# New instruction orders for eight graphs per core, with the cap taken as a minimum and identity products near the end

## What was changed

The four lists are replaced. PE's new list has 14 more products of the identity with itself, `keep`, eight of them before and after the first two `qk` steps, one later in the start, and five after `sumsT` 5; their results are not read. VectorE's conversion of the gate's bias, `gate_rows`, moves from between `max` 5 and `sum0` 2 to after `max` 1. GpSimd's `norm`, `x_res` and `clip` steps have new places. The buffer `ds` grows from two to four rows of one number per head: the sums go to rows 0 and 2, row 3 holds the bound, and `cap` becomes a minimum over rows 2 and 3, written to row 1. ScalarE reads rows 0 and 1.

```diff
@@ -67,82 +67,85 @@
...
     "PE": [
...
-        ("warm", 6, 7), ("warm", 7, 7), ("warm", 8, 7), ("warm", 9, 7), ("warm", 10, 7), ("qk", 0, 0), ("qk", 1, 1),
-        ("qk", 2, 2), ("qk", 3, 3), ("qk", 4, 1), ("qk", 5, 2), ("s", 0, 0, 1), ("s", 1, 2, 3), ("qk", 6, 4),
...
-        ("pv0", 6, 5), ("qwT", 3, 3), ("sumsT", 2, 4), ("h", 4, 6), ("pT", 14, 3), ("pT", 15, 0), ("f", 6, 5),
-        ("v", 7, 7), ("gate", 3, 0), ("x1T", 5, 4), ("gate", 4, 1), ("wb", 3, 3, 4, 5), ("qwT", 4, 7), ("h", 5, 6),
-        ("pv0", 7, 7), ("pv1", 3, 3), ("x1T", 6, 6), ("f", 7, 7), ("wb", 4, 2, 3, 4), ("sumsT", 3, 6), ("h", 6, 5),
-        ("gate", 5, 7), ("qwT", 5, 2), ("x1T", 7, 3), ("pv1", 4, 4), ("h", 7, 3), ("wb", 5, 4, 5, 6), ("qwT", 6, 0),
-        ("sumsT", 4, 2), ("pv1", 5, 0), ("wb", 6, 4, 5, 6), ("qwT", 7, 3), ("sumsT", 5, 0), ("pv1", 6, 3),
-        ("wb", 7, 4, 5, 6), ("sumsT", 6, 3), ("pv1", 7, 4), ("gate", 6, 6), ("sumsT", 7, 4), ("gate", 7, 0),
+        ("warm", 6, 7), ("warm", 7, 7), ("warm", 8, 7), ("warm", 9, 7), ("warm", 10, 7), ("keep", 0, 7),
+        ("keep", 1, 7), ("keep", 2, 7), ("qk", 0, 0), ("qk", 1, 1), ("keep", 3, 7), ("keep", 4, 7), ("keep", 5, 7),
+        ("keep", 6, 7), ("keep", 7, 7), ("qk", 2, 0), ("qk", 3, 1), ("qk", 4, 0), ("qk", 5, 2), ("keep", 8, 1),
+        ("qk", 6, 0), ("qk", 7, 2), ("s", 0, 0, 1), ("s", 1, 3, 4), ("qk", 8, 5), ("qk", 9, 0), ("qk", 10, 1),
+        ("v", 0, 6), ("qk", 11, 2), ("v", 1, 3), ("pT", 0, 2), ("pT", 1, 1), ("v", 2, 6), ("s", 2, 1, 2),
...
+        ("gate", 2, 2), ("wb", 2, 5, 6, 7), ("pT", 14, 3), ("h", 3, 1), ("x1T", 4, 3), ("pv1", 2, 5), ("pT", 15, 1),
+        ("h", 4, 3), ("sumsT", 2, 5), ("x1T", 5, 1), ("pv0", 6, 4), ("pv0", 7, 0), ("qwT", 3, 6), ("gate", 3, 7),
+        ("f", 6, 4), ("f", 7, 0), ("h", 5, 1), ("wb", 3, 3, 4, 5), ("qwT", 4, 6), ("gate", 4, 2), ("x1T", 6, 0),
+        ("pv1", 3, 3), ("wb", 4, 4, 5, 6), ("h", 6, 0), ("sumsT", 3, 3), ("gate", 5, 1), ("qwT", 5, 4), ("x1T", 7, 0),
+        ("pv1", 4, 5), ("h", 7, 0), ("wb", 5, 3, 4, 5), ("sumsT", 4, 7), ("qwT", 6, 6), ("pv1", 5, 6),
+        ("wb", 6, 3, 4, 5), ("sumsT", 5, 6), ("keep", 9, 0), ("qwT", 7, 0), ("pv1", 6, 3), ("wb", 7, 4, 5, 7),
+        ("gate", 6, 0), ("sumsT", 6, 5), ("pv1", 7, 3), ("keep", 10, 6), ("keep", 11, 6), ("keep", 12, 6),
+        ("keep", 13, 6), ("sumsT", 7, 3), ("gate", 7, 1),
...
     "ACT": [
-        ("xhi", 0), ("whi", 0), ("xhi", 1), ("whi", 1), ("whi", 2), ("whi", 3), ("whi", 4), ("qkout", 0), ("whi", 5),
-        ("qkout", 1), ("qkout", 2), ("xhi", 2), ("qkout", 3), ("xhi", 3), ("qkout", 4), ("qkout", 5), ("neg", 0),
...
+        ("xhi", 0), ("whi", 0), ("xhi", 1), ("whi", 1), ("qkout", 0), ("whi", 2), ("whi", 3), ("whi", 4),
+        ("qkout", 1), ("whi", 5), ("qkout", 2), ("xhi", 2), ("qkout", 3), ("xhi", 3), ("qkout", 4), ("neg", 0),
...
     "DVE": [
-        ("xlo", 0), ("wlo", 0), ("xlo", 1), ("wlo", 1), ("wlo", 2), ("wlo", 3), ("wlo", 4), ("wlo", 5), ("mask", 0),
-        ("wlo", 6), ("max", 0), ("mask", 1), ("max", 1), ("vout", 0), ("wabs", 0), ("rden0", 0), ("rden0", 1),
-        ("vout", 1), ("wlo", 7), ("mask", 2), ("clo", 0), ("mask", 3), ("max", 2), ("clo", 1), ("max", 3),
-        ("sum0", 0), ("rden0", 2), ("stats0", 0), ("wlo", 8), ("mv0", 0), ("sum0", 1), ("vout", 2), ("rden0", 3),
-        ("vout", 3), ("stats0", 1), ("mv0", 1), ("mask", 4), ("x1lo", 0), ("max", 4), ("mask", 5), ("clo", 2),
-        ("x1lo", 1), ("clo", 3), ("max", 5), ("gate_rows", 0), ("sum0", 2), ("wlo", 9), ("ds", 0), ("stats0", 2),
-        ("vout", 4), ("mv0", 2), ("rden0", 4), ("cap", 0), ("sum0", 3), ("rden0", 5), ("hb", 0), ("ds", 1),
-        ("cap", 1), ("hb", 1), ("stats0", 3), ("e", 0), ("mask", 6), ("x1lo", 2), ("mv0", 3), ("mask", 7), ("clo", 4),
...
-        ("mv1", 2), ("x1lo", 7), ("mixb", 3), ("ds", 6), ("sum1", 3), ("cap", 6), ("stats1", 3), ("e", 5),
-        ("rden1", 4), ("mv1", 3), ("f_raw", 4), ("ds", 7), ("cap", 7), ("hb", 7), ("e", 6), ("rden1", 5), ("mixa", 4),
-        ("f_raw", 5), ("mixb", 4), ("sum1", 4), ("e", 7), ("rden1", 6), ("mixa", 5), ("f_raw", 6), ("mixb", 5),
-        ("ex", 6), ("stats1", 4), ("mixa", 6), ("mv1", 4), ("sum1", 5), ("rden1", 7), ("mixb", 6), ("f_raw", 7),
-        ("stats1", 5), ("ex", 7), ("mv1", 5), ("sum1", 6), ("mixa", 7), ("stats1", 6), ("mixb", 7), ("mv1", 6),
-        ("sum1", 7), ("stats1", 7), ("mv1", 7), ("out", 7),
+        ("wlo", 0), ("xlo", 0), ("xlo", 1), ("wlo", 1), ("wlo", 2), ("wlo", 3), ("wlo", 4), ("wlo", 5), ("mask", 0),
+        ("max", 0), ("wlo", 6), ("rden0", 0), ("mask", 1), ("max", 1), ("gate_rows", 0), ("vout", 0), ("mask", 2),
+        ("wabs", 0), ("wlo", 7), ("max", 2), ("rden0", 1), ("clo", 0), ("mask", 3), ("vout", 1), ("max", 3),
+        ("sum0", 0), ("vout", 2), ("rden0", 2), ("stats0", 0), ("mv0", 0), ("vout", 3), ("wlo", 8), ("rden0", 3),
+        ("vout", 4), ("clo", 1), ("mask", 4), ("x1lo", 0), ("clo", 2), ("mask", 5), ("sum0", 1), ("max", 4),
+        ("wlo", 9), ("stats0", 1), ("max", 5), ("mv0", 1), ("sum0", 2), ("ds", 0), ("rden0", 4), ("cap", 0),
+        ("stats0", 2), ("x1lo", 1), ("hb", 0), ("mv0", 2), ("vout", 5), ("ds", 1), ("hb", 1), ("cap", 1), ("x1lo", 2),
...
+        ("x1lo", 7), ("mixa", 3), ("cap", 6), ("mixb", 3), ("sum1", 3), ("stats1", 3), ("e", 5), ("rden1", 4),
+        ("mv1", 3), ("f_raw", 4), ("ds", 7), ("hb", 7), ("cap", 7), ("e", 6), ("mixa", 4), ("rden1", 5), ("mixb", 4),
+        ("f_raw", 5), ("sum1", 4), ("stats1", 4), ("e", 7), ("mixa", 5), ("rden1", 6), ("mv1", 4), ("mixb", 5),
+        ("f_raw", 6), ("sum1", 5), ("ex", 6), ("stats1", 5), ("mixa", 6), ("rden1", 7), ("mv1", 5), ("f_raw", 7),
+        ("mixb", 6), ("ex", 7), ("sum1", 6), ("mixa", 7), ("stats1", 6), ("mixb", 7), ("mv1", 6), ("sum1", 7),
+        ("stats1", 7), ("mv1", 7), ("out", 7),
...
     "POOL": [
-        ("heads", 0), ("xlo", 2), ("xlo", 3), ("norm", 0), ("norm", 1), ("xlo", 4), ("xlo", 5), ("x_res", 0),
-        ("x_res", 1), ("consts", 0), ("norm", 2), ("rstd0", 0), ("norm", 3), ("rstd0", 1), ("xlo", 6), ("clip", 0),
-        ("xlo", 7), ("clip", 1), ("prod", 0), ("norm", 4), ("prod", 1), ("qwlo", 0), ("rstd0", 2), ("norm", 5),
-        ("rows", 0), ("qwlo", 1), ("rows", 1), ("hq", 0), ("hq", 1), ("x_res", 2), ("rstd0", 3), ("prod", 2),
...
+        ("heads", 0), ("xlo", 2), ("xlo", 3), ("norm", 0), ("xlo", 4), ("x_res", 0), ("xlo", 5), ("clip", 0),
+        ("norm", 1), ("norm", 2), ("rstd0", 0), ("clip", 1), ("norm", 3), ("xlo", 6), ("x_res", 1), ("x_res", 2),
+        ("consts", 0), ("xlo", 7), ("prod", 0), ("rstd0", 1), ("qwlo", 0), ("rstd0", 2), ("norm", 4), ("prod", 1),
+        ("rows", 0), ("qwlo", 1), ("x_res", 3), ("hq", 0), ("rows", 1), ("norm", 5), ("prod", 2), ("hq", 1),
...
@@ -250,7 +253,8 @@
         h = sb("h", [P, H_PLACES, D])
         sumsT = sb("sumsT", [P, D + P])
         prod = sb("prod", [P, 2, H1, HD1 + 1])
-        ds = sb("ds", [P, 2, H1])
+
+        ds = sb("ds", [P, 4, H1])
         rw = sb("rw", [P, 2, 2, H1])
 
         q_hot = sb("q_hot", [P, 2, THIRDS, D // THIRDS + 1])
@@ -788,7 +792,7 @@
                                        scale=STEEP).then_inc(s_qwhi, 1)
                     if not_seen(s_qwlo, k - 1):
                         act.wait_ge(s_qwlo, k - 1)
-                    act.activation(rw[:, k % 2], ds[:], ACT.Exp, scale=STEEP).then_inc(s_rw, 1)
+                    act.activation(rw[:, k % 2], ds[:, 0:2, :], ACT.Exp, scale=STEEP).then_inc(s_rw, 1)
                 elif name == "qwTo":
 
                     if not_seen(pe["wb"], k - 1):
@@ -937,12 +941,15 @@
                         dve.wait_ge(s_rw, k)
                     if not_seen(s_prod, k + 1):
                         dve.wait_ge(s_prod, k + 1)
-                    dve.tensor_reduce(ds[:].rearrange("p a h -> p (a h)"),
-                                      prod[:].rearrange("p a h e -> p (a h) e"), AX_X, ALU.add).then_inc(s_ds, 1)
+                    dve.tensor_reduce(ds[:, 0:3:2, :], prod[:], AX_X, ALU.add).then_inc(s_ds, 1)
                 elif name == "cap":
                     if not_seen(s_ds, k + 1):
                         dve.wait_ge(s_ds, k + 1)
-                    dve.tensor_scalar(ds[:, 1, :], ds[:, 1, :], CAP, None, ALU.min).then_inc(s_cap, 1)
+                    if k == 0:
+                        if not_seen(s_shift, 4):
+                            dve.wait_ge(s_shift, 4)
+                    dve.tensor_reduce(ds[:, 1, :], ds[:, 2:4, :].rearrange("p a h -> p h a"), AX_X,
+                                      ALU.min).then_inc(s_cap, 1)
                 elif name == "hb":
                     if k == 0:
                         if not_seen(s_b1, 1):
@@ -1100,6 +1107,7 @@
                     if not_seen(s_shift, 2):
                         pool.wait_ge(s_shift, 2)
                     pool.tensor_scalar(prod[:, :, :, HD1], ds_shift[:], 1.0, None, ALU.mult).then_inc(s_shift, 1)
+                    pool.memset(ds[:, 3, :], CAP).then_inc(s_shift, 1)
 
```

(42 more changed lines are left out.)

## What the kernel has to compute

```python
# layer 0: attention with 6 heads of 64 over the graph's neighbours
q, k, v = (_heads(x @ W + b) for W, b in ((Wq, bq), (Wk, bk), (Wv, bv)))
scores = jnp.einsum('bhqd,bhkd->bhqk', q, k) / np.sqrt(64) + jnp.where(adj, 0.0, NEG)[:, None]
x = _layernorm(x + merge(softmax(scores) @ v) @ Wf + bf)
# layer 1: graph attention with 12 heads of 32
h = jnp.einsum('bnd,ade->bane', x, W)
attn = tanh(h) @ w_src + swapaxes(tanh(h) @ w_dst, 2, 3)
attn = jnp.where(attn >= 0, attn, 0.2 * attn)
attn = softmax(jnp.where(adj[:, None], attn, -999.0))
feat = elu(merge(attn @ h + b))
gate = sigmoid(x @ H_w.T + H_b)
x = _layernorm(x + gate * feat + (1.0 - gate) * x)
```

## Where the time went without the edit

| what | before |
| --- | --- |
| time, median of 3 runs | 149.12 us |
| the profiled execution, its own time | 148.89 us |
| its span, slowest core (all cores 144.9 to 147.3) | 147.3 us |
| PE busy | 128.6 us (87%) |
| VectorE (DVE) busy | 100.9 us (69%) |
| ScalarE (ACT) busy | 89.7 us (61%) |
| GpSimd (POOL) busy | 80.2 us (54%) |

### Profiler output for the unedited kernel

How to read it: one execution, slowest core, us unless ns; L and a number is a source line. 1 busy time by engine, 2 the same in 40 slices (tenths; PEclk the granted TensorE clock), 3 DMA queues, 4 the chain that set the end, 5 groups by cost and what they waited for, 6 DMA issues and landing times.

```text
span 147.3 us, 3931 instructions; the slowest of 8 cores (144.9 to 147.3 us)
## 1 busy us (share of the span) xinstructions
PE 128.6 (87%) x1254; PEld 117.0 (79%) x1254; DVE 100.9 (69%) x185; ACT 89.7 (61%) x268; POOL 80.2 (54%) x114
## 2 busy tenths in 40 slices
PE   4869899989979997999999999999999996598800
PEld 4769799979979896999889988989978984376700
DVE  2443293706794689756468777975989989959991
ACT  4439639965997759418324975778346747642461
POOL 5301203895055804197582789078388897790241
PEclk9999999999999999999999999999999999959985
DMA  4999999800000000000000000000000100200042
GB/s 117 215 290 286 295 326 333 289 22 2 0 0 0 4 0 2 4 0 0 0 4 0 0 7 2 0 4 0 0 0 7 53 7 0 109 4 0 0 160 107
DMA packets 4195, 9.76 MB, mean 66 GB/s; under 512 B 464, under 2 KB 2256, under 8 KB 4176
## 3 DMA queue, kind: packets, MB, share of 16 engines
q1 hardware_dynamic: 4176, 9.52, 20.7%
HBM read 7.95 MB, written 1.57 MB: 65 GB/s over the span
## 4 chain that ended last, share of the span: by engine, by line
PE 59%; DVE 12%; issue 12%; ACT 5%; DMA 5%; POOL 3%; SPq 1%; POOLq 0%; DVEq 0%; ACTq 0%
PE banks L484 34%; DMA weights<-wqk 5%; PE banks L530 4%; PE banks L553 4%; PE banks L628 4%; PE banks L633 3%; PE banks L540 3%; ACT probs L706 3%; DVE weights L979 2%; PE banks L614 2%; PE banks L572 2%; POOL probs L1125 2%; DVE gate_rows L860 1%; PE banks L642 1%; DVE neg_max L898 1%
## 5 line engine op out<-in xcount | busy, mean ns | idle before, releaser
L1125 POOL TENSOR_TENSOR probs<-probs,rden 128x768 f32<-128x768 f32 x8 | 11.8, 1471 | 19.3 <-DVE rden L905 19.3
L706 ACT ACTIVATE probs<-masked,neg_max 128x128 f32<-128x128 f32 x48 | 18.6, 390 | 3.0 <-DVE neg_max L898 3.0
L1136 POOL TENSOR_TENSOR prod<-th,const 128x768 f32<-128x768 f32 x8 | 14.7, 1843 | 6.9 <-ACT th L749 6.7
L484 PE MATMUL banks<-xT,w_q 128*128 128x256 f32 x108 | 15.2, 286 | 2.6 <-DVE w_q L849 0.9
L484 PEld LDWEIGHTS banks<-xT,w_q 128*128 128x128 f32 x108 | 13.5, 189 | 3.4 <-issue 3.3
L887 DVE TENSOR_TENSOR masked<-banks,neg 128x768 f32<-128x768 f32 x8 | 7.6, 949 | 11.9 <-PE banks L530 11.9
L484 PE MATMUL banks<-xT,w_k 128*128 128x256 f32 x108 | 14.7, 282 | 1.1 <-DVE x_res L917 1.1
L1073 POOL TENSOR_TENSOR rstd<-mv,minus_half 128x1 f32<-128x1 f32 x16 | 8.8, 548 | 11.2 <-DVE mv L1044 8.4
L484 PEld LDWEIGHTS banks<-xT,w_k 128*128 128x128 f32 x108 | 13.5, 189 | 1.5 <-issue 1.5
L484 PE MATMUL banks<-w_v,xT 128*128 128x384 f32 x72 | 13.9, 340 | 0.8 <-DVE x_res L917 0.8
L484 PE MATMUL banks<-w_h,x1T 128*128 128x384 f32 x72 | 14.3, 343 | 0.3 <-DVE x1T L842 0.3
(11 more groups left out here) (110 smaller groups left out, 304.2 us busy)
## 6 DMA issues: line engine op xcount, KB each, us to landing
x_res<-xn SPq DMA_DIRECT2D x4, 384.0 KB, 12.5
y<-x_res SPq DMA_DIRECT2D x8, 192.0 KB, 1.8
x_in<-xt SPq DMA_DIRECT2D x3, 384.0 KB, 10.6
w_stage<-wts SPq DMA_DIRECT2D x2, 576.0 KB, 10.3
weights<-wts SPq DMA_DIRECT2D x2, 576.0 KB, 12.5
weights<-wqk SPq DMA_DIRECT2D x2, 384.0 KB, 7.6
const<-cst SPq DMA_DIRECT2D x1, 592.0 KB, 10.7
x_in<-xt SPq DMA_DIRECT2D x1, 387.0 KB, 2.9
```

The lines of the kernel that those rows point to most:

```text
L484: last = te.matmul(dst, left(a, kt), right(b, kt), start=(kt + n == 0 and not begun), stop=(kt == KT - 1 and n == 2))
L706: last = act.activation(probs0[:, k % 2, b, j * P:(j + 1) * P], masked[:, k % 2, n, :], ACT.Exp, bias=neg_max[:, k % 2, n:n + 1], accum_ou ...
L1125: pool.tensor_tensor(probs, probs, per_head(rden0[:], P), ALU.mult).then_inc(s_norm, 1)
L1136: pool.tensor_tensor(prod[:, :, :, 0:HD1], th[:].rearrange("p (h e) -> p h e", h=H1).unsqueeze(1).broadcast_to([P, 2, H1, HD1]), w_ds.rear ...
```

## Timing with the edit

Run time went down by 1.2%.

The changed kernel takes 147.45 us, the median of 20 runs, beside 149.17 us for the kernel before in the same rounds. The ratio is 0.9879, with a 95% interval of 0.9854 to 0.9904. In some executions of either kernel some cores ran at a granted clock near 0.82 for nearly the whole span and the time was near 160 us, and a few others were over 1.5% above the fastest; these are left out of every comparison. The granted clock is given as a share of full speed.

What follows compares the result with a forecast made beforehand. PE was taken to bound the middle and VectorE the end; 149.1 - 0.7 (gate's bias) - 0.2 (cap) - 0.4 (late clock) + 0.2 (identity products) = 148.0 us, range 146.2 to 150.2 us.

Steps and rivals of the forecast that it cites:

- The side: Whole kernel: faster by over 0.5% has a chance of 0.52, within 0.5% 0.25, slower by over 0.5% 0.23.
- PE is full in the middle, so a delay before it is passed on whole: From 60 to 90 us: PE busy 29.99 of 30 us, so reordering other engines there gains nothing and earlier delays pass whole.
- The conversion of the gate's bias: Just before PE fills up: moved, it should take 0.55 instead of 1.94 us, offering 1.4 us; half counted, 0.7 us.
- The cap: Same few elements, mostly off the path: nothing counted before the end, 0.2 us gained there.
- The late fall of the clock: Near the end, six groups of eight products slow from 0.22 to 0.43 us, costing 1.3 us; a third regained, 0.4 us.
- The identity products themselves: Early ones fall into PE's idle time, but some late ones stand in its queue: 0.2 us lost.
- The feared wait at the value copies: About 30 to 60 us: bias conversion, waiting for its load ahead of the value copies, delays PE; 150.5 us.

## Looking back

### Why the prediction was right, and which of its terms were not

The prediction was 148.0 us, 1.1 us below 149.1, in a range of 146.2 to 150.2. Measured were 147.45 us and 1.7 us. The side and the range hold; the terms of the sum do not have the sizes that were given, and that the total came this near is in part luck.

**The main cause.** Two parts make the gain: PE waits less on its way to the stretch in which it is full, and the cap is no longer held up by GpSimd. With the new cap alone in the old lists the ratio was 0.9913, with the new lists alone and the old cap 0.9930 (in an earlier set 0.9998), with both 0.9815 in the same rounds and 0.9879 in the first ones. By the span of the typical core, the median over all cores, the lists take off 1.6 us. On core 0 before, PE was idle from 15 to 60 us in four places, for 0.72, 0.59, 0.75 and 1.07 us, 3.1 us in all:

```profile
15.55 1.61 PE L530 MATMUL banks<-kT,qT 64*128 64x128 f32 x24 [0.72 <-ACT kT L695]
...
29.96 1.30 PE L484 MATMUL banks<-xT,w_q 128*128 128x256 f32 x9 [0.59 <-POOL xT L381]
...
43.24 1.80 PE L484 MATMUL banks<-w_v,xT 128*128 128x384 f32 x9 [0.75 <-DVE x_res L917]
...
57.79 1.30 PE L484 MATMUL banks<-xT,w_k 128*128 128x256 f32 x9 [1.07 <-DVE x_res L917]
```

With the changed kernel, timed again at full clock, there is one wait, of 1.8 us. The difference of 1.3 us is handed on through the full stretch: the pass that makes the weights of graph 0 starts at 68.9 instead of 70.0 us, that of graph 1 at 76.3 instead of 78.0 us, and VectorE's last pass at 140.85 instead of 142.35 us. The cap adds 0.6 to 0.8 us. On core 0, with the new lists, the kernel with the old cap is 0.98 us behind at VectorE's last pass; 0.3 us of that come at two held passes at 113 and 119 us, where VectorE is full, and 0.35 us at a handover near 85 us that was not explained.

**PE is full in the middle, so a delay before it is passed on whole: right.** PE was busy for 30.00 of 30 us from 60 to 90 us. The exchange of two neighbours in VectorE's list at 26 us, the first value copy put ahead of the conversion of the gate's bias, shows it: PE's wait of 1.8 us went, and the typical span fell by 1.9 us, each kernel set against the kernel before in its own rounds (4.3 us below it with the exchange, 2.4 us without).

**The conversion of the gate's bias, 1.4 us on offer and half of it counted: the step that failed.** The prediction took it that in its new place the conversion would not be held by GpSimd. It was: with PE at full clock, its two passes took 0.96 and 1.99 us, the second until 29.1 us, right behind GpSimd's addition over two graphs that ended at 28.7 us. PE waited 1.8 us for the value copy behind it, where it had waited 1.07 us before. The move made this one wait longer. What the lists gained, they gained at PE's other three waits, of 0.72, 0.59 and 0.75 us, which the prediction had not looked at. That the term has the right sign (0.7 counted, 1.3 measured) is luck.

**The cap, 0.2 us: the term that was mis-sized.** The prediction took the cap for mostly off the path, counted nothing for it before the end and 0.2 us there, and named no row for that size. The one long pass, 1.41 us at 65 us, was indeed off the path: on core 0 its 1.2 us were gone 5 us later. But the new form measured 0.6 us on the typical core in the old lists, 0.8 us in the new ones, and 1.9 us of the time in the new ones (148.63 to 146.76). Part of that is the clock of the slowest core: on the mean the slowest core was 1.7 us above the typical one with the old cap and 0.8 us with the new. The metric is the slowest of eight cores, so a fall of the clock on a single core can set the time.

**The late fall of the clock, worth 1.3 us, and a third of it counted: right in kind, its size and cause open.** Core 4 of before was at half clock from 129 to 132 us, and two other cores fell too; no core of the changed kernel did so between 115 and 132 us in its two profiles. Without the five late identity products the slowest cores were 1.2 us longer at nearly the same typical core, and one core of the profile had the fall, which began ahead of the place of four of the five. The prediction's reason, that the products do not fill the gap ahead of the groups, is true, as the gap of over 1 us is still there, but the clock mostly stayed up all the same. Whether that is the products' doing stays open: the ratios with them and without, 0.9815 and 0.9842, have overlapping intervals (0.9775 to 0.9856 and 0.9793 to 0.9891), and the new cap in the old lists, without any of them, also brought the slowest core nearer to the typical one (1.2 us above it, 1.8 before).

**The identity products themselves: a cost of 0.2 us was counted, and in the time it is larger.** In the spans none shows: without the late products the typical core was at 143.9 us, with them at 143.7, and without the early ones, in other rounds, at 143.6. But the time stood 2.4 us above the slowest core with all 14 products and 1.55 us without the late ones; without the early ones it was 1.5 us, as in the kernel before, and in the first rounds of the changed kernel 2.7 us. So the 14 together cost some 0.9 to 1.2 us outside the spans, where no trace shows what is done, and removing either part of them was enough to save that. For the late ones this uses up most of what the slowest cores gain. The fall of the clock to 0.81 early was not foreseen; the last section shows where it cost nothing and where it did.

**The feared wait at the value copies** was named as the strongest way to the other side, with 150.5 us. It came, 1.8 us long, at 28 us, with the conversion of the gate's bias ahead of the first value copy. What held the conversion was GpSimd's addition, though, and not its load, which the prediction gave as the instance. And PE's idle time ahead of the full stretch was still 1.3 us less, because the other waits were gone. So the place was right, the reason only in part, and the size too dark.

### What to carry to other kernels

A small step between SBUF tiles that another engine can hold back is best given a form that is not held, as with the minimum over pairs; for steps that stay held, look at what waits behind them in their list, as exchanging two neighbours gave the typical core a further 1.9 us where all of the change had given 2.4. Before trusting a reordering, list every wait of the bounding engine ahead of its full stretch, for both kernels, and sum them. When the metric is the slowest of eight cores, look at the spans of all of them, and at the difference between the time and the longest span, since a gain on the typical core may not reach either.

### What the hardware showed that was not expected

A slower clock that costs nothing where it covers a wait. The changed kernel was profiled twice. These are core 5 of the first profile and core 5 of the second, from 18 to 30 us (PE's busy time and records come first, the granted clock is the third number from the right).

```profile
18.00:30.00 12.00, 12.00 (x90) 11.76 (x90) 7.35 (x9) 6.92 (x22) 4.59 (x3) 0.81 0.88 300
```

```profile
18.00:30.00 12.00, 10.20 (x90) 9.71 (x88) 8.62 (x9) 8.08 (x25) 4.99 (x4) 1.00 0.97 306
```

The same 90 records of products pass in 12 us either way. At 1.00 PE works for 10.20 us and waits 1.8 us for the value copy; at 0.81, between the levels of 1.2 and 2.4 GHz, the wait is filled. So on this core the early fall did not lengthen the kernel, and the typical core was 143.5 us with it and 143.7 us without.

It was not free on every core. On cores 2 and 3 of the first profile the lower clock came later, from 28 us on, when PE had reached the wait of 1.8 us, and so fell on the work behind it. Core 2 was at half clock for a while too (0.62 on average from 30 to 34 us). Their spans are 146.2 and 145.2 us, beside 143.2 us of core 5. The page of core 2 has the wait:

```profile
L488 PE MATMUL banks<-w_v,xT 128*128 128x384 f32 x72 | 14.5, 346 | 1.8 <-DVE v L879 1.8
```

So a profile at a lower clock can hide a wait on some cores and show it on others. On core 5 PE showed no wait at all between 13 and 62 us, and from that core alone the step that was worth another 1.9 us was not to be seen.

The level agrees with the Trainium skill, page "TensorE: Matmul & The Clock Gate", Part 1, which has a limit on peak current that takes a whole die to 13/16 of the clock when three of its cores run dense products. That it is the whole die does not agree with these runs, by which it is pairs of cores: in the first profile it lasted 15.7 us on cores 4 and 5 and 5.3 us on cores 6 and 7 of the same die, and in the profile of the kernel with the exchange cores 2 and 3 had a mean clock of 0.82 while cores 0 and 1 had 0.98 and 0.99. The same kernel met the lower clock on all eight cores in one set of rounds and on none in another.
